# A three-layer graph network with a mixture of experts on one core: dense source tiles of a layer begun in the last slots of the layer before

## The chip, the cores and the metric

The kernel runs on one core of a Trainium2 chip. The metric is the device time of one execution in microseconds (us), less is better. Engines: PE is TensorE (PEld its weight loads), DVE VectorE, ACT ScalarE, POOL GpSimd, SP SyncE, which here only issues DMAs.

## The reference

Three GIN layers over 6250 nodes of 256 features and 106250 edges (self loops among them), then a mixture of eight experts. What matters here is that each layer's aggregation reads the rows that the layer before wrote, for arbitrary sources:

```python
def gin(h, Wa, ba, Wb, bb):
    agg = h + jax.ops.segment_sum(h[src], dst, num_segments=n)
    hid = jax.nn.relu(agg @ Wa + ba)
    return hid @ Wb + bb
h = bn(jax.nn.relu(gin(x, W1a, b1a, W1b, b1b)), g1, be1)
h = bn(jax.nn.relu(gin(h, W2a, b2a, W2b, b2b)), g2, be2)
h = bn(jax.nn.relu(gin(h, W3a, b3a, W3b, b3b)), g3, be3)
```

After that: `x = x + h`, layer norm, gate, dispatch of each token to one expert, two matmuls per expert, the result added to x.

## The kernel before

A layer is called a run: run 0, run 2 and run 3 are the three layers (run 1 is a slow repair that is skipped for these edges). The text calls them the first, second and third layer. In each layer the edges, sorted by destination, are handled in two ways.

**Gathered groups.** A group has 512 edges. A slot `s` of a layer is one group: POOL issues four indirect DMAs (`gather`, line 946, the DMA on line 952), each fetching 128 rows of 2 KB from `h_dram` into one of three slots of the ring `rows`; PE sums them into destination windows (`sum_rows`, lines 1459 and 1461: eight matmuls), ACT copies the sum out, PE transposes it two slots later (`turn_sums`, line 1472), DVE adds it into `agg` (line 1967). A gather of slot s waits until PE has summed slot s-3. The first layer has 142 slots, the others 108.

**Dense tiles.** The edges of the first 100 groups are also held as a matrix of small counts in DRAM (`a8_dram`), built during the first layer. The second and third layers have 3 passes of 50 source tiles each, 150 tiles; a tile (`dense_tile`, matmul on line 1561) is eight matmuls of 512 columns that accumulate in PSUM banks 0 to 3, and DVE evicts after each pass. ACT casts the counts of a tile (`cast_tile`, line 1202). SP loads five tiles at a time, a unit (`load_unit`, lines 733 and 737: 640 KB of counts, 1280 KB of rows), into one of two buffers. Tile t of 150 stands in slot `t * 97 // 150`, so the tiles end in slot 96.

**Blocks of the MLP.** When the 256 nodes of a block have all their sums, PE runs the two matmul steps and a transpose in three successive slots (`mlp_first` lines 1386 and 1389, `mlp_second` line 1400, `mlp_turn` line 1412), ACT applies bias and relu, DVE gathers statistics and splits rows into high and low parts (line 1898), and SP stores the new rows to `h_dram` for the next layer (`store_rows`, line 707). `plan_blocks` gives each block its slot, at least four slots apart. In the second and third layers the last planned block is in slot 115, though the last group is summed in slot 107, and the slot loop has 119 slots. `finish_layer` then does the last two blocks, the second of them short.

**Between layers.** POOL may gather rows of the next layer only when all stores of the last have landed (`rows_out`, `short_out`). SP loads the next layer's first two units after the same wait. After the third layer POOL clears a tile (line 980), which lets SP load x again (lines 687, 689), once SP has issued the degrees of the last planned block (line 716), which wait for PE's steps. The batch norm of the third layer (DVE line 2137, ACT line 1269) and x together start the next stage (DVE line 2183).

Each engine's order is written out by hand as a loop over slots. The core of SP's loop in the second and third layers:

```python
for s in range(SLOTS_END[run]):
    for u in range(2, units_of(run)):
        if tile_slot(run, (u - 1) * UNIT[run]) == s:
            load_unit(run, u)
    if s - 3 in PLAN[run]:
        n = ORDER[run].index(PLAN[run][s - 3])
        if not last:
            store_rows(run, n)
        next_degs(run, n)
```

## Time and profile before

| | us |
|---|---|
| median of 3 runs | 2838.51 (2835.91 to 2842.87) |
| the profiled execution | 2845.76 |
| its span | 2844.0 |
| PE busy | 2344.5 (82% of the span) |
| POOL busy | 1718.3 (60%) |
| DVE, ACT busy | 1315.2 (46%), 1183.0 (42%) |
| mean busy share of the DMA engines | 0.75, 249 GB/s |

Times in the rows are microseconds from the span's start. The first layer's gathers end near 991, the second layer's run from 1018.6 to 1594.9, the third layer's from 1661.3 to 2228.4, and the part after the graph network starts at 2274.5. PE's busy time is no proof that it is the limit: matmul ends are modelled, so what ends a wait decides.

### The profile page before, as it was taken

How to read it: one execution, taken by the hardware profiler on the slowest of the kernel's cores; microseconds unless marked ns; L12 is line 12 of the kernel's file. 1: busy time of each engine (PE TensorE's matmuls, PEld its weight loads, DVE VectorE, ACT ScalarE, POOL GpSimd, SP SyncE). 2: the span in 40 equal slices, each digit the busy share in tenths (PEclk: the TensorE clock that was granted, in tenths of full speed). 3: DMA queues.
4: the chain of work that ended last, by engine and by line, in shares of the span. 5: the costliest groups of instructions: out<-in, count | busy, mean ns of one | idle time of the engine just before them, and what ended most of it. 6: DMA issues, size and time to landing. Idle time of an engine off the chain costs nothing.

```text
span 2844.0 us, 40687 instructions
## 1 busy us (share of the span) xinstructions
PE 2344.5 (82%) x12546; PEld 1902.7 (67%) x12546; DVE 1315.2 (46%) x3010; ACT 1183.0 (42%) x2316; POOL 1718.3 (60%) x1680
## 2 busy tenths in 40 slices
PE   2566877889898678999999678999998773799998
PEld 1344655656676557788787457788787572688887
DVE  5666665667676322222333222222223264476676
ACT  3233544455456233444443133444443241364553
POOL 3777666567677647777677347777777206234344
PEclk8578999899999889999999678999999765899999
DMA  6768999899899879999998369989897564233322
GB/s 210 234 193 241 316 304 298 281 302 317 302 311 334 260 252 329 315 340 334 316 326 277 124 246 328 316 308 313 306 319 237 168 233 138 85 112 104 106 93 45
DMA packets 297896, 708.99 MB, mean 249 GB/s; under 512 B 36035, under 2 KB 151820, under 8 KB 290009
## 3 DMA queue, kind: packets, MB, share of 16 engines
q0 software_dynamic: 123056, 394.64, 42.6%
q1 hardware_dynamic: 172458, 310.22, 31.5%
q8 instruction: 99, 1.62, 0.2%
q10 hardware_dynamic: 2176, 1.63, 0.2%
q14 instruction: 107, 0.88, 0.1%
HBM read 608.89 MB, written 95.15 MB: 248 GB/s over the span
## 4 chain that ended last, share of the span: by engine, by line
PE 46%; issue 5%; DVE 5%; POOL 4%; DMA 2%; ACT 1%; SPq 1%; DVEq 0%; POOLq 0%; ACTq 0%
PE bank L1561 20%; PE bank L1721 5%; PE bank L1459 4%; PE bank L1461 3%; PE bank L1386 3%; PE bank L1400 3%; POOL rows L952 2%; PE bank L1389 2%; PE bank L1699 2%; PE bank L1472 2%; POOL dispatch_dram L989 1%; PE bank L1619 1%; PE bank L1638 1%; DVE hmid_parts L2323 1%; DMA h_late<-h_dram 1%
## 5 line engine op out<-in xcount | busy, mean ns | idle before, releaser
L952 POOL DMA_INDIRECT rows<-h_dram,idx_cols x1432 | 1474.5, 1030 | 662.2 <-issue 414.1
L1561 PE MATMUL bank<-a_late,h_late 128*128 128x512 f32 x2400 | 604.5, 402 | 36.0 <-DMA h_late<-h_dram 30.7
L1561 PEld LDWEIGHTS bank<-a_late,h_late 128*128 128x128 f32 x2400 | 447.4, 191 | 138.0 <-issue 50.1
L1459 PE MATMUL bank<-rows,onehot 128*128 128x256 f32 (+1 forms) x1432 | 412.4, 317 | 144.3 <-issue 97.1
L1967 DVE TENSOR_TENSOR agg<-agg,bank 128x256 f32 x358 | 149.0, 416 | 725.1 <-PE bank L1472 720.6
L1459 PEld LDWEIGHTS bank<-rows,onehot 128*128 128x128 f32 x1432 | 289.4, 202 | 165.8 <-issue 159.7
L1149 ACT COPY partial<-bank 128x256 f32<-128x256 f32 (+1 forms) x358 | 133.5, 373 | 600.5 <-PE bank L1461 600.5
L1461 PE MATMUL bank<-rows,onehot 128*128 128x256 f32 x1432 | 381.8, 296 | 0.0
L1951 DVE TENSOR_TENSOR onehot<-iota,rel_cols 128x512 fp32r<-128x512 f32 x358 | 246.0, 688 | 201.4 <-PE bank L1461 194.8
L1202 ACT CAST a_late<-a_late 128x1024 fp32r<-128x1024 uint8 x300 | 303.4, 1049 | 14.8 <-issue 10.2
L1461 PEld LDWEIGHTS bank<-rows,onehot 128*128 128x128 f32 x1432 | 292.1, 204 | 0.2
L1561 PE MATMUL bank<-a_first,h_first 128*128 128x512 f32 x800 | 227.6, 430 | 57.8 <-DMA h_first<-h_dram 57.5
L1178 ACT ACTIVATE stage<-digit 128x640 uint8<-128x640 int32 x240 | 176.2, 735 | 230.6 <-DVE digit L2027 222.0
L1016 POOL DMA_INDIRECT out_dram<-region,numbers x64 | 84.2, 1316 | 235.8 <-DVE region L2311 202.4
L1561 PEld LDWEIGHTS bank<-a_first,h_first 128*128 128x128 f32 x800 | 156.7, 203 | 93.6 <-issue 42.0
L1721 PE MATMUL bank<-w_parts,hmid_parts 128*128 128x256 f32 (+1 forms) x1536 | 199.7, 289 | 0.0
L2019 DVE TENSOR_SCALAR src_hot<-iota,win_cols 128x640 bf16<-128x640 f16 x480 | 199.2, 437 | 0.0
L1499 PE MATMUL bank<-src_hot,dst_hot 128*128 128x320 bf16 x480 | 152.8, 330 | 51.8 <-ACT agg L1165 31.3
L1721 PEld LDWEIGHTS bank<-w_parts,hmid_parts 128*128 128x128 f32 (+1 forms) x1536 | 190.4, 191 | 1.1 <-issue 0.2
L1386 PE MATMUL bank<-agg,w_gnn 128*128 128x256 f32 x600 | 169.9, 418 | 7.1 <-DVE row_out L1898 7.0
L1699 PE MATMUL bank<-bufT_parts,w_parts 128*128 128x512 f32 (+1 forms) x768 | 174.3, 388 | 0.3 <-DVE bufT_parts L2287 0.3
L1699 PEld LDWEIGHTS bank<-bufT_parts,w_parts 128*128 128x128 f32 x768 | 145.4, 190 | 27.1 <-issue 0.7
(262 smaller groups left out, 3078.2 us busy)
## 6 DMA issues: line engine op xcount, KB each, us to landing
h_late<-h_dram SPq DMA_DIRECT2D x60, 1280.0 KB, 8.0
h_first<-h_dram SPq DMA_DIRECT2D x100, 512.0 KB, 8.4
a_late<-a_dram SPq DMA_DIRECT2D x60, 640.0 KB, 7.9
h_dram<-row_out SPq DMA_DIRECT2D x48, 512.0 KB, 4.8
rows<-h_dram,idx_cols POOLq DMA_INDIRECT x1432
a_dram<-stage SPq DMA_DIRECT2D x12, 1600.0 KB, 8.0
agg<-in_L_ffn_w_dram SPq DMA_DIRECT2D x16, 1024.0 KB, 5.4
a_first<-a_dram SPq DMA_DIRECT2D x100, 128.0 KB, 8.4
```

The costliest lines, as they stand in the source:

```text
L952: pool.indirect_dma_start(row_slot(o)[:, c, 0:2 * D].bitcast(F32), None, h_dram[LAYER_OF[run]], bass.IndirectOffsetOnAxis(ap=idx_cols[:, c ...
L1178: nc.scalar.activation(stage8[:, :, i, w % 2 * P:(w % 2 + 1) * P], digit[:, d % 2, :].rearrange("p (j n) -> p j n", n=P), ACT.Copy, accum_ ...
L1202: nc.scalar.copy(a_of(run)[:, t % A_RING[run], :].rearrange("c (s n) -> c s n", n=NODES_B), a8_of(run)[:, q, :, t % UNIT[run], :]).then_in ...
L1386: ins = pe.matmul(to, wgt(run, 0, k, m), agg[:, k, idx * NODES_B:idx * NODES_B + size], start=(k == 0), stop=(run <= 1 and k == HALVES - 1))
L1459: pe.matmul(to[:, 0:width], onehot[:, o % 2, c, :], row_slot(o)[:, c, D:D + width], start=(c == 0), stop=False)
L1461: ins = pe.matmul(to[:, 0:D], onehot[:, o % 2, c, :], row_slot(o)[:, c, 0:D], start=False, stop=(c == CHUNKS - 1))
L1499: pe.matmul(bank[2][:, 0:QH], marks, hots[:, 0:QH], start=first, stop=last)
L1561: ins = pe.matmul(bank[per_half * m + w][:, :], h_of(run)[:, q, i, part * D + m * P:part * D + (m + 1) * P], a_of(run)[:, t % A_RING[run], ...
L1699: ins = pe.matmul(bank[q % 4][:, 0:cols], w_parts[:, 0, a, k * FF + f * P:k * FF + (f + 1) * P], bufT_parts[:, b, k, n * HALF_T * P:n * HA ...
L1721: ins = pe.matmul(bank[4 + c % 2][0:m, 0:D], hmid_parts[n][:, a, f, at:at + m], w_parts[:, 1, b, f * D:(f + 1) * D], start=(f == 0 and a + ...
L1951: dve.tensor_tensor(onehot[:, o % 2], iota[:, :].unsqueeze(1).to_broadcast([P, CHUNKS, P]), rel_cols[:, col:col + CHUNKS].unsqueeze(2).to_ ...
L2019: dve.tensor_scalar(src_hot[:, n % S_RING, 0:QS], iota16[:, :], win_cols[:, w % 2, 1, k:k + 1], win_cols[:, w % 2, 2, k:k + 1], ALU.is_equ ...
```

## The change

Dense tiles of the second layer begin in the first layer's slot 139, those of the third layer in the second layer's slot 87, one in each slot, and one, one, one and five of them follow between the steps of `finish_layer`. So 13 tiles of the second layer and 31 of the third stand in the layer before; the others fill slots 0 to 84 of their own layer. Blocks from slot 80 on (128 in the first layer) stand three slots apart. The sources' order within a pass changes so that the early tiles use rows that are stored by then, and each load of rows waits for just the stores it needs. SP issues the loads of the last slots ahead of the last two stores. The ring of cast tiles has 6 places for 10, and some buffers move so that the second layer's may be filled during the first. The steps of the short block use banks 4 and 5.

The rules of the order, and what they give:

```diff
-A_RING = (4, 0, 10, 10)
+A_RING = (4, 0, 6, 6)
-DENSE_SLOTS = 97
+DENSE_SLOTS = 85
+BLOCK_SLOTS, LATE_BLOCK_SLOTS, LATE_FROM = 4, 3, (128, 0, 80, 80)
+END_TILES = (1, 1, 1, 5)
+J_ORDER = (2, 3, 0, 1, 4)
...
+def early_from(run):
+    return FLAG_AT + 5 if run == 2 else DENSE_SLOTS + 2
...
+def early_slots(run):
+    if run == 0:
+        return []
+    end = SLOTS_END[before(run)]
+    slots = list(range(early_from(run), end))
+    for k, n in enumerate(END_TILES):
+        slots += [end + k] * n
+    return slots
...
-    return t * DENSE_SLOTS // tiles_of(run)
+    early = len(early_slots(run))
+    return (t - early) * DENSE_SLOTS // (tiles_of(run) - early) if t >= early else -1
...
-            s += 4
+            s += BLOCK_SLOTS if s < LATE_FROM[run] else LATE_BLOCK_SLOTS
```

| | first layer | second | third |
|---|---|---|---|
| slot loop, before | 146 | 119 | 119 |
| slot loop, now | 144 | 110 | 110 |
| last planned block, before | 142 | 115 | 115 |
| last planned block, now | 140 | 104 | 103 |
| dense tiles in the layer's own slots, before | 200 in 34 to 133 | 150 in 0 to 96 | 150 in 0 to 96 |
| now | the same | 137 in 0 to 84 | 119 in 0 to 84 |
| last slots of its passes, before | | 31, 64, 96 | 31, 64, 96 |
| now | | 22, 53, 84 | 12, 48, 84 |

In `load_unit` and at a layer's end on SP and PE:

```diff
                 if run > 2 or old > 0:
                     sp.wait_ge(dense_done, tile_no(run, old))
+                first = j * P * DIGITS
+                if here == run and run > 0:
+                    sp.wait_ge(rows_out, 16 * FULL * run)
+                    sp.wait_ge(short_out, 16 * run)
+                elif run > 0:
+                    blocks, with_short = stored_before(here, range(first, min(first + P * DIGITS, NPAD)))
+                    sp.wait_ge(rows_out, 16 * (FULL * here + blocks))
...
+            def finish_rows(run):
+                for k in range(2):
+                    for r, u in units_in(run, SLOTS_END[run] + k):
+                        load_unit(run, r, u)
+                for n in (FULL - 1, FULL):
+                    if run < RUNS - 1:
+                        store_rows(run, n)
+                        if run > 1:
+                            next_degs(run, n)
+                for k in range(2, len(END_TILES)):
+                    for r, u in units_in(run, SLOTS_END[run] + k):
+                        load_unit(run, r, u)
...
-            def finish_layer(run):
-                for step in (mlp_first, mlp_second, mlp_turn):
+            def finish_layer(run, fast=True):
+                for k, step in enumerate((mlp_first, mlp_second, mlp_turn)):
                     step(run, FULL - 1)
                     step(run, FULL)
+                    if fast:
+                        for tile in tiles_in(run, SLOTS_END[run] + k):
+                            dense_tile(*tile)
+                if fast:
+                    for tile in tiles_in(run, SLOTS_END[run] + 3):
+                        dense_tile(*tile)
```

ACT's `finish_layer` casts those tiles between its steps in the same way. PE's wait for the flag moves from the first layer's end to slot 139.

**PE, end of the second layer.** The steps of the last two blocks (`fm` holds hidden values; `agg,w_gnn` is the first step, `fm,w_gnn` the second, `ident,fm` the transpose). Before:

```order
L1400 MATMUL bank<-fm,w_gnn 128x256 [waits u_ready,hid_ready]
L1400 MATMUL bank<-fm,w_gnn 128x256 x3
L1400 MATMUL bank<-fm,w_gnn 128x128 [waits u_ready,hid_ready]
L1400 MATMUL bank<-fm,w_gnn 128x128 x3
L1412 MATMUL bank<-ident,fm 128x128 [waits u_ready]
L1412 MATMUL bank<-ident,fm 128x128 x3
L1412 MATMUL bank<-ident,fm 128x128 [waits u_ready]
L1412 MATMUL bank<-ident,fm 128x128
L1606 COMPARE_AND_BRANCH
```

and now:

```order
L1641 MATMUL bank<-a_late,h_late 128x512 [waits a_ready]
L1641 MATMUL bank<-a_late,h_late 128x512 x7
L1479 MATMUL bank<-fm,w_gnn 128x256 [waits u_ready,hid_ready]
L1479 MATMUL bank<-fm,w_gnn 128x256 x3
L1479 MATMUL bank<-fm,w_gnn 128x128 [waits u_ready,hid_ready]
L1479 MATMUL bank<-fm,w_gnn 128x128 x3
L1641 MATMUL bank<-a_late,h_late 128x512 [waits a_ready]
L1641 MATMUL bank<-a_late,h_late 128x512 x7
L1491 MATMUL bank<-ident,fm 128x128 [waits u_ready]
L1491 MATMUL bank<-ident,fm 128x128 x3
L1491 MATMUL bank<-ident,fm 128x128 [waits u_ready]
L1491 MATMUL bank<-ident,fm 128x128
```

A tile of eight matmuls now stands ahead of the second step and another ahead of the transposes; six more follow them, the last of which also waits for `h_in0`.

**PE, end of the third layer**, from the transposes of the last two groups (`ident,partial`) on. Before:

```order
L1472 MATMUL bank<-ident,partial 128x128 [waits added,partial_copied]
L1472 MATMUL bank<-ident,partial 128x128
L1386 MATMUL bank<-agg,w_gnn 128x256 [waits deg_in0,hid_ready,added,u_read,evicted,wa_scaled]
L1386 MATMUL bank<-agg,w_gnn 128x256
L1389 MATMUL bank<-late_row,c_row 128x256
L1386 MATMUL bank<-agg,w_gnn 128x256 x2
L1389 MATMUL bank<-late_row,c_row 128x256
L1400 MATMUL bank<-fm,w_gnn 128x256 [waits u_ready,hid_ready]
L1400 MATMUL bank<-fm,w_gnn 128x256 x3
L1386 MATMUL bank<-agg,w_gnn 128x256 [waits hid_ready,deg_in1,u_read,added,wa_scaled]
```

and now:

```order
L1551 MATMUL bank<-ident,partial 128x128 [waits added,partial_copied]
L1551 MATMUL bank<-ident,partial 128x128
L1551 MATMUL bank<-ident,partial 128x128 [waits added,partial_copied]
L1551 MATMUL bank<-ident,partial 128x128
L1465 MATMUL bank<-agg,w_gnn 128x256 [waits hid_ready,u_read,deg_in0,added]
L1465 MATMUL bank<-agg,w_gnn 128x256
L1468 MATMUL bank<-late_row,c_row 128x256
L1465 MATMUL bank<-agg,w_gnn 128x256 x2
L1468 MATMUL bank<-late_row,c_row 128x256
L1465 MATMUL bank<-agg,w_gnn 128x128 [waits u_read,hid_ready,deg_in1]
```

Two planned blocks stood between the last group and the final two; now the final two follow the last group's transpose at once.

**SP, end of the second layer** (`row_out`, `short_row_out` are the rows to store). Before, the stores end the layer:

```order
L707 DMA h_dram2<-row_out_70 128x2x512
L716 DMA late_row<-deg_dram 1x128
L808 UNCONDITIONAL_BRANCH
L707 DMA h_dram2<-row_out_70 128x2x512
L716 DMA late_row<-deg_dram 1x256
L707 DMA h_dram2<-short_row_out_71 128x512
L716 DMA late_row<-deg_dram 1x256
```

and now:

```order
L799 DMA a8_late_53<-a8_dram 128x4x1280
L812 DMA h_late_54<-h_dram2 128x2560
L769 DMA h_dram2<-row_out_70 128x2x512
L778 DMA late_row<-deg_dram 1x128
L769 DMA h_dram2<-row_out_70 128x2x512
L778 DMA late_row<-deg_dram 1x256
L769 DMA h_dram2<-short_row_out_71 128x512
L778 DMA late_row<-deg_dram 1x256
L799 DMA a8_late_53<-a8_dram 128x4x1280
L812 DMA h_late_54<-h_dram2 128x2560
L799 DMA a8_late_53<-a8_dram 128x4x1280
L812 DMA h_late_54<-h_dram2 128x2560
```

Unit loads of the third layer (`a8_late`, `h_late` from `h_dram2`) stand ahead of the last stores, and two more behind the short block's store.

## Rows read from the trace of the kernel before

**Rows 1.** The page's DMA issues: KB each, median us from issue to landing.

```profile
h_late<-h_dram SPq DMA_DIRECT2D x60, 1280.0 KB, 8.0
```

**Rows 2.** Windows: us, busy of each engine, PEclk granted, DMA share, GB/s.

```profile
1018.60:1138.70 120.10, 95.67 (x489) 79.81 (x490) 23.98 (x42) 44.95 (x62) 89.87 (x93) 0.91 0.94 335
1138.70:1543.10 404.40, 397.07 (x2088) 324.95 (x2087) 114.71 (x226) 172.80 (x274) 291.77 (x301) 1.00 0.92 323
...
1594.90:1661.30 66.40, 50.44 (x139) 32.94 (x137) 11.43 (x30) 11.52 (x28) 0.03 (x1) 0.58 0.12 43
1661.30:1779.30 118.00, 96.88 (x478) 81.34 (x479) 24.02 (x42) 43.97 (x62) 89.36 (x93) 0.88 0.95 340
1779.30:2177.80 398.50, 392.46 (x2029) 320.00 (x2029) 103.30 (x209) 163.76 (x259) 296.48 (x300) 1.00 0.89 306
```

**Rows 3.** Timeline of POOL: first gathers of last and first slots, and the memset.

```profile
983.22 1.27 POOL L952 DMA_INDIRECT rows<-h_dram,idx_cols  x1 [0.30 <-PE bank L1461]
...
1018.60 0.96 POOL L952 DMA_INDIRECT rows<-h_dram,idx_cols  x1 [30.36 <-SPq L627]
...
1590.25 0.94 POOL L952 DMA_INDIRECT rows<-h_dram,idx_cols  x1 [0.30 <-issue]
...
1661.30 0.94 POOL L952 DMA_INDIRECT rows<-h_dram,idx_cols  x1 [66.37 <-DMA h_dram<-short_row_out]
...
2223.55 1.14 POOL L952 DMA_INDIRECT rows<-h_dram,idx_cols  x1 [0.30 <-issue]
...
2228.44 0.33 POOL L980 MEMSET region<- 128x256 f32 x1
```

**Rows 4.** Timeline of PE, second layer: one period of four slots.

```profile
1243.11 0.60 PE L1412 MATMUL bank<-ident,fm 128*128 128x128 f32 x4
...
1246.56 3.82 PE L1561 MATMUL bank<-a_late,h_late 128*128 128x512 f32 x16
1250.22 0.38 PE L1472 MATMUL bank<-ident,partial 128*128 128x128 f32 x2
...
1264.36 0.60 PE L1412 MATMUL bank<-ident,fm 128*128 128x128 f32 x4
```

**Rows 5.** Timeline of PE, end of the second layer.

```profile
1639.17 2.05 PE L1386 MATMUL bank<-agg,w_gnn 128*128 128x256 f32 x4 [1.55 <-DVE row_out L1898]
...
1649.20 5.19 PE L1400 MATMUL bank<-fm,w_gnn 128*128 128x256 f32 x16
...
1655.11 0.44 PE L1412 MATMUL bank<-ident,fm 128*128 128x128 f32 x2 [0.28 <-ACT fm L1108]
```

**Rows 6.** Timeline of PE, end of the first layer.

```profile
993.02 0.55 PE L1459 MATMUL bank<-rows,onehot 128*128 128x258 f32 x1 [5.72 <-DMA rows<-h_dram,idx_cols]
...
1004.54 4.52 PE L1386 MATMUL bank<-agg,w_gnn 128*128 128x256 f32 x16 [1.55 <-DVE row_out L1898]
...
1011.72 1.11 PE L1412 MATMUL bank<-ident,fm 128*128 128x128 f32 x6
```

**Rows 7.** The chain of waits, a fourth gather's landing near the third layer's end.

```profile
2222.30 3.69 DMA rows<-h_dram,idx_cols
...
2226.09 0.55 PE bank L1459
...
2228.14 1.71 PE bank L1386 x4
```

**Rows 8.** Timeline of all engines, end of the third layer.

```profile
2251.62 12.55 SPq L687 DMA_DIRECT2D region<-in_x_dram  x7
...
2254.09 1.03 PE L1386 MATMUL bank<-agg,w_gnn 128*128 128x256 f32 x4
...
2259.47 2.88 PE L1400 MATMUL bank<-fm,w_gnn 128*128 128x256 f32 x16
...
2266.99 2.16 ACT L1269 ACTIVATE fm<-agg,bn_w 128x896 f32<-128x896 f32 x2 [0.82 <-DVE bn_w L2148]
...
2274.49 2.21 DVE L2183 TENSOR_TENSOR region<-region,bank 128x512 f32<-128x512 f32 x4 [7.54 <-DMA region<-in_x_dram]
```

More of the change, by code:

```diff
@@ L173, in unit_place, with before @@
     return q, len(range(q, units_of(0), U_RING[0])) + v // U_RING[2] + 1
+def before(run):
+    return 0 if run == 2 else 2
+def early_from(run):
[8 more added lines that the diff above has]
+    return slots
 def tile_slot(run, t):
@@ L178, in tile_slot, with units_in @@
         return DENSE_AT + t * PASS_SLOTS // SRC_TILES
-    return t * DENSE_SLOTS // tiles_of(run)
+    early = len(early_slots(run))
+    assert early < SRC_TILES
+    return (t - early) * DENSE_SLOTS // (tiles_of(run) - early) if t >= early else -1
 def tiles_in(run, s):
-    return [t for t in range(tiles_of(run)) if tile_slot(run, t) == s]
+    tiles = [(run, t) for t in range(tiles_of(run)) if tile_slot(run, t) == s]
+    after = {0: 2, 2: 3}.get(run)
+    if after:
+        tiles += [(after, t) for t, at in enumerate(early_slots(after)) if at == s]
+    return tiles
+def units_in(run, s):
+    units = []
+    if run == 0:
+        if s == DENSE_AT - 2:
+            units += [(0, 0), (0, 1)]
+        units += [(0, u) for u in range(2, units_of(0)) if tile_slot(0, (u - 2) * UNIT[0]) == s]
+    after = {0: 2, 2: 3}.get(run)
+    if after and s == early_from(after) - 2:
+        units += [(after, 0), (after, 1)]
+    for r, t in tiles_in(run, s):
+        if r > 0 and t % UNIT[r] == 0 and 1 <= t // UNIT[r] < units_of(r) - 1:
+            units.append((r, t // UNIT[r] + 1))
+    return units
 def pass_end(run, p):
@@ L800, in _ @@
                 with sp.If(later > 0):
-                    for n in range(FULL - 1):
+                    for n in range(FULL + 1):
                         if not last:
@@ L827, in _ @@
                 sp.end_ifs()
-                for n in (FULL - 1, FULL):
-                    if not last:
-                        store_rows(run, n)
-                        next_degs(run, n)
             def keep_batch(i, whole):
@@ L1220, in fast_later @@
                         scale_wa(run)
-                    for t in tiles_in(run, s + 1):
-                        cast_tile(run, t)
+                    for tile in tiles_in(run, s + 1):
+                        cast_tile(*tile)
                     if 0 < s <= slots_of(run):
@@ L1225, in fast_later @@
                     mlp_steps(run, s)
[L1227 to L1228 removed]
+            def finish_layer(run, fast=True):
+                for k, step in enumerate((mlp_hid, mlp_u, mlp_rows_hi)):
                     step(run, FULL - 1)
                     step(run, FULL)
+                    if fast:
+                        for tile in tiles_in(run, SLOTS_END[run] + k + 1):
+                            cast_tile(*tile)
                 act.wait_ge(bn_var, run + 1)
@@ L1572, in fast_later @@
                     mlp_steps(run, s)
-                    for t in tiles_in(run, s):
-                        dense_tile(run, t)
+                    for tile in tiles_in(run, s):
+                        dense_tile(*tile)
                     if 2 <= s < slots_of(run) + 2:
```

107 lines of the change are left out of this document (60 added, 47 removed).

## The prediction, as recorded before the run

> **What bounds the kernel now.** I read the windows first. In the second layer's slots 23 to 97 PE is busy 397 of 404 us, and in the third layer's 392 of 398.5 [rows 2]. That would make PE the limit. But in slots 0 to 22, where no block of the MLP stands, PE is busy only 96.9 of 118.0 us in the third layer and the pace is 118.0 / 23 = 5.13 us a slot. POOL's timeline says why: a gather keeps POOL 0.94 to 0.95 us and 0.30 us of issue stand before the next [rows 3], so four cost at least 4 x 1.25 = 5.0 us. The layers' gathers thus have a floor of 5.13 us a slot, and PE's own pace in the middle, 404.4 / 75 = 5.39 and 398.5 / 75 = 5.31 us, is only 0.2 to 0.3 above it.
>
> The larger losses are at the ends. Between the first gather of the last slot and the first of the next layer lie 1018.60 - 983.22 = 35.4 us after the first layer, but 1661.30 - 1590.25 = 71.1 us after the second [rows 3]. PE is busy there, at a mean granted clock of 0.58, so mostly at the lower of its two levels (1.2, not 2.4 GHz), and POOL does nothing [rows 2]. The second layer has three planned blocks from slot 107 on, after or beside the last group, then the final two. After the third layer 2274.49 - 2223.55 = 50.9 us pass until x and the normed rows are added [rows 3, 8].
>
> So what counts is when the last group lands, what PE still has to do then, and how near each layer comes to 5.13 us a slot. I price these.
>
> **Unit prices.** Two tiles take 1250.22 - 1246.56 = 3.66 us, 1.83 each. A period of four slots takes 1264.36 - 1243.11 = 21.25 us, with six tiles (11.0); four groups and one block are the other 10.3 [rows 4]. A group's sum can begin 3.75 + 3.8 = 7.6 us after its first gather: three more gathers at 1.25, then 2226.09 - 2222.30 [rows 7]. From the last transpose's end (1655.11 + 0.44) to the next gather: 5.8 us, splitting and storing [rows 3, 5].
>
> **A, first to second layer: +2 us.** The last planned block moves from slot 142 to 140, so its three steps, and the waits between them, leave the stretch from 993.02 to 1004.54. In come two tiles before the final blocks and two between their steps. Now: sum from 993.0 at the half rate to 994.9 or so (2228.14 - 2226.09 = 2.05 for eight matmuls there [rows 7]), transposes 1.4, two tiles 3.7, copy and add 1.5, first steps 4.5, tile 1.8, second steps 2.9 [rows 8], tile 1.8, transposes 1.1: about 1014, against 1011.72 + 1.11 = 1012.8 [rows 6]. With parts of it at half rate I take +2. Bounds: -3, if ACT's and DVE's waits are hidden behind the tiles; +10, if all four tiles cost double and the sum lands late. The other tiles of the end (six) follow the last transpose and lie beside the store and the gathers' landing: 5.8 + 7.6 = 13.4 us of cover for 11.0. Were that cover gone, PE would start slot 0 late by what is left, but the ring of three slots bears some 6 us of lateness.
>
> **B, second layer: 0 us.** 137 tiles in 85 slots are 1.61 a slot, 6.45 in four: 11.8 + 10.3 = 22.1 us, 5.52 a slot in slots 23 to 84, against 5.39: 62 x 0.13 = +8. Of it some 5 are absorbed: PE may fall behind POOL from 7.6 us to about three slots before POOL must wait. In slots 85 to 107 there is one tile and a third of a block in each, under the floor by the same prices: 13 slots gain 5.39 - 5.13 = 0.26 each, -3. Slots 0 to 22 took 120.1 us and the third layer's 118.0 [rows 2]: with PE ready when the first group lands, -2. The sum is -2; for evictions that now come while PE is behind I take 0, bounds -6 and +8.
>
> **C, third layer: -12 us.** 119 tiles in 85 slots are 5.6 in four: 10.2 + 10.3 = 20.5 us, 5.13 a slot, exactly the gathers' floor (and this layer has no transposes of blocks). From slot 23 to 97 I take 5.15 instead of 5.31: 75 x 0.16 = 12. Before and behind nothing changes. Bounds: -16 (5.10), -3 (the jitter of unequal slots keeps the old pace nearly).
>
> **D, second to third layer: -35 us.** The three late blocks are done by slot 106. Left after the last gather's start: 7.6 to the sum, sum 1.0, two tiles 3.7, transposes 0.8, copy and add 1.5, first steps of the final two 5.4 (2259.47 - 2254.09 [rows 8]; at the lower clock 1649.20 - 1639.17 = 10.0 [rows 5]), tile 1.8, second steps 2.9 (5.2 at the lower clock), tile 1.8, transposes 1.1, and 5.8 to the gather: 33.4 us, all at the full clock. With everything of PE at the lower clock it would be 48. PE is busier here than before, so I stay near the first: 36, for 71.1 before. Bounds -38 and -23. The last early tile waits for a unit whose load SP issues only behind the short block's store; it lands 8 us later [rows 1], that is after the gathers have begun. That tile will stall PE a few us, but the first group lands 7.6 us after the gathers' start anyway, so I price it at nothing within the bounds; without that cover it costs up to 6 us at the third layer's start.
>
> **E, third layer to the next stage: -21 us.** SP's x loads waited for the last planned block's first step (2251.62, 23 us after the memset at 2228.44 [rows 3, 8]). That block is now in slot 103, so the memset, 4.9 us after the last slot's first gather, releases them: 4.9 + 12.6 to issue + 10.3 to land and add = 27.8 us. The other path: 7.6, sum 2.0, transposes and adds 3, then 2266.99 - 2254.09 = 12.9 to the norm and 3 to the first transposes: 28.5. The two arrive together; I take 30 instead of 50.9. Bounds -23 and -12 (PE at its lower clock).
>
> Waits added on SP (rows stored) find stores of ten slots ago; PE's flag wait at slot 139 comes two slots after DVE sets it; A_RING 6 still holds more than the two tiles that ACT casts ahead. I price these at zero; behind each stand the sums and through them the gathers.
>
> **The sum:** 2 + 0 - 12 - 35 - 21 = -66 us. The profiled execution is 2845.76 (span 2844.0), so 2780 for it; the median of runs, 7.3 lower, gives 2838.5 - 66 = **2772.5**.
>
> Two rules to weigh. First, mean clock 0.58 stood in the stretch after the second layer, whose steps wait for ACT and DVE in turn [rows 2]. The Trainium skill, "TensorE: Matmul & The Clock Gate", section "Why this matters for your kernels", tells authors to leave no idle gaps between bursts, or the engine falls to its half rate; by it the tiles between the steps would hold the full clock, and D would be 33.4 instead of 36. Second, the last sum of the first layer began 9.8 us after its first gather, not 7.6, PE waiting 5.72 us for rows [rows 3, 6]. The same skill, "DMA: Bandwidth & Descriptors", section "Queues, rings and completion order", says that each DMA engine takes turns, packet by packet, among the queues with work; by it the unit loads that now run in the last slots delay the last landing, and A and D would each be about 2 us worse.
>
> **Rivals.**
> 1. *The layer ends stay at the low clock and the tiles lengthen them.* For it: clock 0.58 now. Against: more work per slot there. A +10, D -23, E -12, the rest as above: -37, 2801. Chance 0.13.
> 2. *All goes at its best:* A -3, B -6, C -16, D -38, E -23 = -86; half-way there is 2760. Chance 0.09.
> 3. *The early tiles do not run early,* because their loads are held behind the last stores: 44 tiles x 1.83 = 81 us return, less some 30 of idle time at the two starts: -15, 2823. Against: the order shows their loads ahead of the stores. Chance 0.04.
> 4. *Slower: late unit loads stop PE in the last slots.* A tile that waits for its unit holds back the sum queued behind it, and after three slots the gathers. Nine units serve the 44 early tiles; a load that is issued only when its tile is due costs 8.0 us [rows 1]: 72 us, above the 66 gained: 2845. It decides from 7.3 us a unit, and is slower beyond the bound from 8.3. Against: five tiles at one a slot give the load 25 us. Chance 0.04, mostly near or beyond the bound.
>
> My forecast has 0.70. What a measurement can tell from no change is about 0.3%, 8.5 us. Faster 0.93; same 0.03; slower 0.04. The range takes in the first two rivals and most of the bounds: 2757 to 2802.
>
> **What would show it.** Right: 35 to 38 us between the last slot's and the next layer's first gather after both layers; 5.1 to 5.2 us a slot in the third layer; the x loads right behind the memset; about 30 us from the last slot's first gather to the first add. Wrong: PE tiles with long waits for `h_late` in slots 87 to 107, a clock near 0.6 between the layers, or a third layer still at 5.3 us a slot, which would mean that neither PE nor POOL alone set its pace.

## The result and the profile after

The changed kernel takes 2812.5 us (median of 8 runs, 2807.5 to 2827.3), the kernel before 2836.2 in the runs beside it: ratio 0.9925, 95% interval 0.9903 to 0.9947. That is 21 us by the ratio (24 by the medians), not 66, and outside the range. The profiled execution is 2825.4 (span 2823.7), 12.9 above its own median; that of the kernel before is 2845.8, 9.5 above its own. Single executions differ by that much, so the experiments below add a second profile of each kernel.

These are windows of the changed kernel: the second layer's slots 0 to 22, 23 to 84 and 85 to 107, the transition, and the third layer's same three (columns as in [rows 2]: us, busy of PE, PEld, DVE, ACT, POOL, PEclk, DMA share, GB/s):

```profile
1012.70:1132.80 120.10, 100.22 (x509) 82.92 (x508) 23.95 (x42) 46.00 (x63) 89.17 (x93) 0.94 0.92 324
1132.80:1479.30 346.50, 341.11 (x1777) 278.69 (x1775) 97.42 (x192) 149.62 (x235) 244.09 (x248) 1.00 0.91 317
1479.30:1609.60 130.30, 118.93 (x561) 92.59 (x562) 37.05 (x76) 43.62 (x79) 86.73 (x89) 0.90 0.84 285
1609.60:1644.20 34.60, 33.87 (x174) 27.35 (x173) 9.20 (x22) 15.88 (x27) 4.13 (x5) 1.00 0.44 143
1644.20:1771.90 127.70, 109.49 (x515) 87.43 (x514) 27.34 (x53) 44.54 (x67) 88.87 (x93) 0.91 0.86 301
1771.90:2103.70 331.80, 316.11 (x1615) 255.92 (x1614) 86.25 (x176) 128.00 (x206) 246.31 (x249) 0.98 0.86 294
2103.70:2217.50 113.80, 86.83 (x370) 64.78 (x368) 34.23 (x70) 20.26 (x51) 86.97 (x89) 0.76 0.71 203
```

The same three parts before were 120.1, 334.5 and 117.1 us in the second layer, 118.0, 330.8 and 113.5 in the third (from the first gathers of the same slots). POOL's timeline gives the ends of the layers, to be read beside [rows 3]:

```profile
972.89 1.28 POOL L1027 DMA_INDIRECT rows<-h_dram,idx_cols  x1 [1.27 <-PE bank L1540]
...
1012.65 0.96 POOL L1027 DMA_INDIRECT rows<-h_dram,idx_cols  x1 [34.57 <-SPq L689]
...
1609.56 1.27 POOL L1027 DMA_INDIRECT rows<-h_dram,idx_cols  x1 [1.24 <-PE bank L1540]
...
1644.15 0.94 POOL L1027 DMA_INDIRECT rows<-h_dram,idx_cols  x1 [29.55 <-DMA h_dram<-short_row_out]
...
2217.49 1.00 POOL L1027 DMA_INDIRECT rows<-h_dram,idx_cols  x1 [0.30 <-issue]
...
2222.24 0.33 POOL L1055 MEMSET region<- 128x256 f32 x1
```

| part | before | now | difference | forecast |
|---|---|---|---|---|
| first layer, to the last slot's first gather | 983.2 | 972.9 | -10.3 | 0 |
| A, first to second layer | 35.4 | 39.8 | +4.4 | +2 |
| B, second layer | 571.7 | 596.9 | +25.2 | 0 |
| D, second to third layer | 71.1 | 34.6 | -36.5 | -35 |
| C, third layer | 562.3 | 573.3 | +11.0 | -12 |
| E, last slot's first gather to first add | 50.9 | 38.0 | -12.9 | -21 |
| the rest | 569.5 | 568.3 | -1.2 | 0 |
| span | 2844.0 | 2823.7 | -20.3 | -66 |

The transition D came out as worked; the layers' insides did not. Three places show why. In the second layer each of the seven blocks of slots 86 to 104 has its first step wait for DVE. This is PE's timeline of one of them (start, duration, engine and line, operation, idle before and releaser):

```profile
1511.98 0.38 PE L1551 MATMUL bank<-ident,partial 128*128 128x128 f32 x2
...
1514.89 1.10 PE L1465 MATMUL bank<-agg,w_gnn 128*128 128x256 f32 x4 [1.58 <-DVE row_out L1992]
...
1516.55 1.57 PE L1465 MATMUL bank<-agg,w_gnn 128*128 128x256 f32 x4
...
1519.19 3.78 PE L1641 MATMUL bank<-a_late,h_late 128*128 128x512 f32 x8
```

and DVE's at the same time:

```profile
1512.61 0.42 DVE L2061 TENSOR_TENSOR agg<-agg,bank 128x256 f32 x1 [2.03 <-PE bank L1551]
1512.94 0.74 DVE L1984 BATCH_NORM_STATS2 bn_st<-fm 128x6 f32<-128x256 f32 x2
1513.61 0.55 DVE L1985 COPY agg<-fm 128x512 f32<-128x512 f32 x1
1514.08 0.67 DVE L1992 TENSOR_TENSOR row_out<-bank,row_out 128x512 fp32r<-128x512 f32 x1
```

DVE adds the sums, then takes the stats and the copy, and only then splits the rows for which PE's next first step waits: a block's transposes and the next block's first step use the same PSUM bank, and they are now in neighbouring slots. And behind the idle time PE gets slower: the tile at 1519.19 takes 3.78 us, twice the 1.83 of [rows 4]. PE's waits over these slots:

```profile
PE bank L1465 <- DVE row_out L1992: 9.3, 7, 1.6
```

The second place is the third layer's slot 15, where PE had all but caught up with the gathers. PE first, then POOL three slots on:

```profile
1731.20 0.35 PE L1538 MATMUL bank<-rows,onehot 128*128 128x256 f32 x1 [1.97 <-issue]
...
1734.12 1.22 PE L1468 MATMUL bank<-late_row,c_row 1*128 1x256 f32 x2
...
1738.42 5.77 PE L1641 MATMUL bank<-a_late,h_late 128*128 128x512 f32 x16
```

```profile
1745.63 1.28 POOL L1027 DMA_INDIRECT rows<-h_dram,idx_cols  x1 [6.59 <-PE bank L1540]
```

Two tiles take 5.77 us for 3.82 [rows 4], the step before them about twice its time, and POOL, three slots ahead, waits 6.6 us for a free place. The same happens at 1903.56 (6.03 us idle, then 6.23 for two tiles).

The third place is the start of the third layer, where the last early tile and two tiles of slot 0 stand ahead of the first sum:

```profile
1649.92 3.49 PE L1641 MATMUL bank<-a_late,h_late 128*128 128x512 f32 x8 [2.52 <-DMA h_late<-h_dram]
1656.34 5.47 PE L1641 MATMUL bank<-a_late,h_late 128*128 128x512 f32 x16 [2.94 <-issue]
1661.65 0.28 PE L1538 MATMUL bank<-rows,onehot 128*128 128x256 f32 x1
```

The first sum begins 17.5 us after the first gather (1644.15), where it began 14.3 after it before. With a ring of three, POOL then waits: from slot 2's first gather to slot 3's pass 8.8 us, 5.6 before.

### The profile page after: what moved, and what is told of

Same layout as the page of the kernel before. It is cut to its first block and busy times, and to the rows that moved or that the text cites. A ratio compares the mean times of both kernels' runs of the same rounds, so it can differ in the third digit from the quotient of the medians.

```text
span 2823.7 us, 40805 instructions
## 1 busy us (share of the span) xinstructions
PE 2346.9 (83%) x12546; PEld 1897.8 (67%) x12546; DVE 1312.8 (46%) x3010; ACT 1184.0 (42%) x2316; POOL 1732.7 (61%) x1680
## 5 line engine op out<-in xcount | busy, mean ns | idle before, releaser
L1641 PE MATMUL bank<-a_late,h_late 128*128 128x512 f32 x2400 | 618.6, 407 | 21.8 <-issue 10.9
L1641 PEld LDWEIGHTS bank<-a_late,h_late 128*128 128x128 f32 x2400 | 452.1, 194 | 129.5 <-issue 32.9
L1641 PE MATMUL bank<-a_first,h_first 128*128 128x512 f32 x800 | 223.0, 423 | 52.8 <-DMA h_first<-h_dram 52.1
L1465 PE MATMUL bank<-agg,w_gnn 128*128 128x256 f32 x600 | 170.7, 418 | 16.1 <-DVE row_out L1992 12.9
```

Source lines behind the costliest of these rows:

```text
L1465: ins = pe.matmul(to, wgt(run, 0, k, m), agg[:, k, idx * NODES_B:idx * NODES_B + size], start=(k == 0), stop=(run <= 1 and k == HALVES - 1))
L1641: ins = pe.matmul(bank[per_half * m + w][:, :], h_of(run)[:, q, i, part * D + m * P:part * D + (m + 1) * P], a_of(run)[:, t % A_RING[run], ...
```

## The experiments

Rows of the table are profiles of single executions, in us between first gathers; "E" as above; the time is the median of the runs, the ratio that to the kernel before in the same round (its median was 2836.2 to 2842.9). The times of e13 and e14 are of one execution each.

| kernel | A | second layer: 0-22, 23-84, 85-107 | D | third layer: 0-22, 23-84, 85-107 | E | time | ratio to before |
|---|---|---|---|---|---|---|---|
| before | 35.4 | 120.1, 334.5, 117.1 | 71.1 | 118.0, 330.8, 113.5 | 50.9 | 2836.2 | |
| before, e14 | 32.9 | 121.2, 336.6, 116.5 | 69.0 | 118.8, 335.6, 115.2 | 45.6 | 2834.7 | |
| changed | 39.8 | 120.1, 346.6, 130.3 | 34.6 | 127.7, 331.8, 113.8 | 38.0 | 2812.5 | 0.9925 |
| changed, e13 | 39.9 | 121.2, 348.6, 122.7 | 34.6 | 123.7, 328.5, 111.5 | 38.5 | 2817.1 | |
| e1 | 40.0 | 118.1, 348.4, 125.6 | 34.6 | 122.8, 326.9, 113.5 | 37.6 | 2810.4 | 0.9897 |
| e2 | 40.6 | 119.8, 348.8, 129.9 | 34.9 | 122.8, 322.6, 113.3 | 37.9 | 2809.7 | 0.9892 |
| e3 | 39.3 | 119.0, 350.6, 113.5 | 34.4 | 122.4, 322.2, 113.3 | 36.9 | 2800.5 | 0.9863 |
| e4 | 27.9 | 122.2, 334.2, 129.1 | 52.8 | 118.2, 335.3, 115.9 | 39.3 | 2822.4 | 0.9958 |
| e5 | 40.8 | 121.1, 347.1, 117.0 | 53.7 | 127.0, 328.5, 111.8 | 37.7 | 2832.0 | 0.9961 |
| e6 | 38.7 | 119.6, 349.2, 113.0 | 34.3 | 123.1, 327.6, 112.5 | 37.6 | 2795.0 | 0.9829 |
| e7 | 39.8 | 121.3, 337.1, 113.0 | 38.2 | 124.8, 326.5, 113.2 | 37.8 | 2796.6 | 0.9840 |
| e8 | 35.4 | 122.1, 338.3, 116.0 | 61.6 | 119.2, 332.4, 113.7 | 46.2 | 2827.9 | 0.9961 |
| e9 | 39.6 | 119.6, 351.1, 113.2 | 34.4 | 124.0, 322.0, 112.1 | 34.4 | 2800.3 | 0.9846 |
| e10 | 30.2 | 117.0, 361.5, 117.1 | 34.6 | 122.5, 326.4, 111.6 | 38.0 | 2802.2 | 0.9854 |
| e11 | 38.5 | 121.3, 338.7, 118.7 | 38.2 | 127.6, 336.9, 113.4 | 35.0 | 2800.8 | 0.9855 |
| e12 | 37.5 | 120.7, 348.8, 113.5 | 34.1 | 124.6, 320.2, 113.0 | 30.0 | 2789.8 | 0.9823 |

The theory was that PE's idle times cost twice: once as waits, once as steps and tiles at the 1.2 GHz level behind them. The rivals: the unit loads beside the gathers; too much work in the last slots.

**e1, fillers in the third layer.**

```diff
+                after(pe, partial_copied, o)
+                if run == 3 and (8 <= s < 15 or 40 <= s < 47):
+                    for _ in range(8):
+                        pe.matmul(to[:, 0:D], onehot[:, o % 2, 0, :], onehot[:, o % 2, 0:2, :].rearrange("p c n -> p (c n)"),
+                                  start=True, stop=True)
                 pe.wait_ge(landed[o % RING], 16 * CHUNKS * (o // RING + 1))
```

> Eight matmuls of one-hot by one-hot, whose sums the group then overwrites, stand ahead of the landing wait in the third layer's slots 8 to 14 and 40 to 46, some 1 us each slot: PE has no long idle time there. Theory (PE that waits for landings drops to its 1.2 GHz level, and each time the first step and two tiles behind it, 8 us too long, hold the gathers back): the gather steps of 11.3 and 10.2 us at slots 18 and 50 go, the third layer from first to last slot's first gather falls from 573.3 to about 560, the kernel to about 2800. Rival (landings late because of the unit loads set the pace; the clock only follows): the layer stays at 570 to 576, the kernel at 2812. Second rival (the fillers only add work): 580 and 2820.

The third layer took 563.2 us and the two long steps were gone. But so they were in e13, the changed kernel itself; both have one step of 9 us at slot 81 instead. The median fell by only 2 us. This is inconclusive: it filled waits that are there in one execution and not in the next.

**e2, thin loads.**

```diff
+                if here == 3:
+                    size = 1
-                sp.dma_start(h_of(run)[:, q].bitcast(F32),
+                sp.dma_start(h_of(run)[:, q, 0:size].bitcast(F32),
```

> In the third layer each load of a unit's rows fetches one of its five sources' rows instead of five (256 KB, not 1280), so the tiles there compute with old rows; instructions and waits are the same. Rival of the clock theory (unit loads beside the gathers delay landings and lengthen the gathers themselves): gathers at 5.0 to 5.1 us a slot, third layer 545 to 555 instead of 573.3, kernel about 2788. Theory of the clock alone: PE still runs ahead and idles, its clock still falls once or twice, the layer comes out at 560 to 573, the kernel between 2800 and 2812.

The third layer took 558.7 us, as e3's 557.8 with full loads, and the kernel 2809.7. In slots 23 to 84 the DMA engines moved 248 GB/s for e3's 304, and the pace was the same, 322.6 / 62 = 5.20 us. The rival of the loads would have given 2788; it falls for the loads of rows. The counts, 640 KB a unit, were still loaded in full.

**e3, the split first.**

```diff
-                    mlp_keep(run, order.index(plan[s - 2]))
                     mlp_rows(run, order.index(plan[s - 2]))
+                    mlp_keep(run, order.index(plan[s - 2]))
```

> DVE takes mlp_rows ahead of mlp_keep in a block's third slot, so PE's first step, which waits 1.45 us for it in each of the seven late blocks of the second layer, waits less. Theory (this wait lies on PE's path, PE being the bound there): slots 85 to 107 of the second layer fall from 130.3 to about 121 us, the kernel by 8 to 10 to about 2803. Rival (PE's busy time of 118.9 us and its clock set the stretch, the wait moves elsewhere): 127 or more, the kernel by 0 to 3.

Windows of e3 in the second layer's slots 23 to 84 and 85 to 107, and PE's waits in the latter:

```profile
1139.10:1489.70 350.60, 345.27 (x1787) 281.78 (x1785) 97.48 (x192) 149.58 (x235) 244.28 (x249) 0.99 0.91 314
1489.70:1603.20 113.50, 106.35 (x560) 84.68 (x560) 37.23 (x76) 43.73 (x79) 86.34 (x88) 1.00 0.93 324
```

```profile
PE bank L1465 <- DVE row_out L1992: 2.3, 5, 0.5
```

The wait falls from 9.3 to 2.3 us, and the stretch from 130.3 to 113.5, 16.8 us: the other 9.8 came back with the clock, 1.00 instead of 0.90, which shows as 12.6 us less busy time (106.35 for 118.93) for the same matmuls. Against the changed kernel's second profile (122.7 us, clock 0.96) the stretch gains 9.2. Four profiles with the old order (changed, e13, e1, e2) have 122.7 to 130.3 us there, four with the split first and nothing else changed there (e3, e6, e9, e12) 113.0 to 113.5; e7, e10 and e11, whose tiles and blocks stand elsewhere, have 113.0 to 118.7. 113.5 is POOL's floor (22 x 5.13 = 113), the number that the forecast had used. The kernel's median is 12 us lower by two lines in another order. The intervals of e3 and the changed kernel still touch (0.9806 to 0.9920 and 0.9903 to 0.9947); those of e6 and e7, which have the same edit and more, lie wholly below the latter. The rival of too much work falls too.

**e4, only the late blocks three apart.**

```diff
-            s += 4
+            s += 4 if s < (128, 0, 80, 80)[run] else 3
```

> The kernel before with its late blocks three slots apart (from slot 128 in the first layer, 80 in the later ones) and nothing else: the slot loops end at 144, 114 and 114, last blocks in 140, 110, 110. Theory: one of the three late blocks moves ahead of the last group where no tile stands beside it (slots 97 to 107) and costs nothing there, so second to third layer 71 to about 60 us, third layer's end 51 to about 42: the kernel 16 to 20 us below the one before, about 2818. Rival (three slots apart costs in the interior what it gives at the end): slots 85 to 107 take 8 to 12 us more in each later layer, kernel within 5 us of the one before.

Its window of slots 85 to 107 of the second layer:

```profile
1461.00:1590.00 129.00, 117.66 (x540) 92.08 (x540) 36.33 (x72) 39.63 (x72) 86.34 (x88) 0.86 0.78 250
```

D fell by 18 us, A by 7.5, E by 12; and slots 85 to 107 lengthened by 12, though no tile stands there from slot 97 on. PE's first steps wait 5.9 us for the split in them, in four waits; in the kernel before none does. So the distance of three slots makes the wait, with or without early tiles. The time, 2822.4, lies between theory and rival.

**e5, the blocks four apart again.**

```diff
-BLOCK_SLOTS, LATE_BLOCK_SLOTS, LATE_FROM = 4, 3, (128, 0, 80, 80)
+BLOCK_SLOTS, LATE_BLOCK_SLOTS, LATE_FROM = 4, 3, (128, 0, 200, 200)
```

> The changed kernel with its later layers' blocks four slots apart again and the early tiles kept (36 of them now; blocks at 103, 107, 111 and 101, 105, 109; slot loops end at 115 and 113). Theory (three slots apart is what makes the first step wait for the rows' split, 1.45 us a block, with falls of the clock behind it): slots 85 to 107 of the second layer about 116 us instead of 130.3; second to third layer about 52 instead of 34.6, the third layer's end about 45 instead of 38; the kernel at 2815 to 2822, near the changed one. Rival (PE simply has too much work there, one tile and the blocks a slot): 126 us or more in that stretch, the kernel at 2830 or more.

Its windows of slots 85 to 107 and of D:

```profile
1495.30:1612.30 117.00, 100.84 (x525) 81.51 (x526) 34.68 (x68) 40.40 (x72) 86.37 (x88) 0.96 0.89 307
1612.30:1666.00 53.70, 51.76 (x248) 40.26 (x247) 12.04 (x29) 23.84 (x39) 3.78 (x4) 1.00 0.47 151
```

Both as expected. E stayed at 37.7 where 45 was expected. At 2832.0 the time is above what the theory gave; the profiled first layer is also 13 us longer than in the changed kernel, with the same program there. Three slots apart are worth 19 us in D and cost 6 to 13 in the second layer, as long as the split comes last. By the ratios, e4 (the distance alone) gains 12 us and e5 (the early tiles alone) 11; the changed kernel has both, and 21.

**e6, fillers at the third layer's end,** on top of e3: e1's lines with `run == 3 and s >= 96`, 12 matmuls, 24 in slot 107.

> On top of e3's order on DVE, 12 matmuls whose sums the group overwrites stand ahead of each landing wait in the third layer's slots 96 to 106 and 24 in slot 107, where PE has no tiles and idles 2 us a slot. Theory (PE's idle time ahead is why the last two blocks' steps run at the 1.2 GHz level): first and second steps behind the last group take about 8 us instead of the 15.5 of the changed kernel's profile, last gather to first add 38 falls to about 30, the kernel 6 to 8 us below e3, about 2793. Rival (the steps are slow because they wait for ACT and DVE in turn, whatever came before): no change from e3, 2800. Second rival (fillers delay the sums): 2 to 4 us slower than e3.

In slots 96 to 106 the granted clock rose from 0.78 (e3) to 1.00, but the last blocks' first steps still began with 2.07 us for four matmuls, and E stayed at 37.6, where 30 was expected: between the 24 fillers and the last group's landing PE idled again, 2.8 us. The median, 2795.0, is 5 below e3, about the spread between runs.

**e7, tiles spread wider,** e3 with `DENSE_SLOTS = 91`.

> On top of e3, a layer's own tiles fill slots 0 to 90 (85 in the change), and the next layer's begin in slot 93: 25 early tiles of the third layer, not 31. Theory (slots 23 to 84 of the second layer are bound by PE at 1.61 tiles a slot: 348 to 351 us): with 1.51 a slot that stretch takes about 336, slots 85 to 107 stay near 114, the third layer stays at 557 to 563 since PE has slack there: the kernel 8 to 12 us below e3, about 2790. Rival (DMA load or the gathers hold the stretch): 345 or more, the kernel as e3 or a little slower.

Its window of the second layer's slots 23 to 84:

```profile
1135.20:1472.30 337.10, 332.00 (x1720) 270.02 (x1719) 97.05 (x191) 143.40 (x230) 242.59 (x249) 0.98 0.93 323
```

Slots 23 to 84 took 337.1 us instead of 350.6, as expected; PE is busy 98% of it in both. D took 38.2, 4 more, and the third layer 564.5, 7 more, so 3 us of the 13.5 are left, 4 in the medians. How the tiles are split between the layers was not what held the kernel back.

**e8, the split first in the kernel before.** The edit of e3.

> The kernel before with the rows' split ahead of the stats and the copy on DVE, and nothing else. Theory (with blocks four slots apart the first step finds the split long done): no change, within 4 us of the kernel before. Rival (the split is late for other waiters too, the stores or ACT's next copy): 8 us or more faster.

The theory missed: ratio 0.9961 (0.9931 to 0.9991), and D 61.6 instead of 71.1 and 69.0. Blocks inside the layer don't wait for the split, but three first steps in D do. Their waits fell only from 5.5 to 4.5 us; the one of [rows 5] is still 1.55. The rest of D's gain is in PE's busy time, 43.7 us for 51.2 and 49.2 with the same 140 matmuls, at a clock of 0.74 for 0.57 and 0.65. That the edit raised the clock is not shown by one profile. In the changed kernel no planned block is left there, and e3 gains nothing in D.

**e9, fillers in every wait of the end,** on top of e6:

```diff
+            def fill(n):
+                for _ in range(n):
+                    pe.matmul(bank[0][:, 0:D], w_gnn[:, LAYER_OF[3], 1, 0, 0:P], w_gnn[:, LAYER_OF[3], 1, 0, :],
+                              start=True, stop=True)
...
-                    for _ in range(24 if s == 107 else 12):
+                    for _ in range(38 if s == 107 else 12):
...
+                    if run == 3 and s == slots_of(run) + 1:
+                        fill(4)
...
+                if run == 3:
+                    fill(4)
                 pe.wait_ge(added, group_no(run, slots_of(run)))
...
                     finish_layer(run)
+                    if run == 3:
+                        fill(24)
```

> As e6, and the matmuls nobody reads now also stand in the waits that were left: 38 ahead of the last group's landing, 4 ahead of its transposes, 4 behind them, 24 between the last second step and the turns of the normed rows. Theory (it takes an unbroken stretch of PE work to hold the 2.4 GHz level; in e6 the one wait left ahead of the last sum let it fall): the first steps of the last two blocks take about 5.4 us and not 10, the second steps 2.9 and not 5.5, last gather to first add about 31 us instead of 38: the kernel 7 us below e6, about 2788. Rival (these steps run slowly whatever PE did before, as they wait for ACT and DVE): 38 us again or, with the fillers in the way, 39 to 41.

The steps came out at the high clock (1.03 us for four matmuls, second steps 2.88), E at 34.4 and not 31: the 24 fillers took 10.5 us, where the turns of the normed rows had begun after 7.2 in e3. The time, 2800.3, is that of e3.

**e10, no early tiles for the second layer,** e3 with `return []` in `early_slots` for run 2 as well.

> On top of e3, the second layer has no early tiles (all 150 in its slots 0 to 84, 1.76 a slot); the third layer's are kept. Theory (PE binds the second layer; the 13 early tiles are worth their time there but lengthen the end of the first layer by the four between the steps): first to second layer about 28 us instead of 39, slots 23 to 85 of the second layer 351 rises by 13 x 62/85 x 1.83 = 17 us, slots 0 to 23 by 0 to 7: the kernel 6 to 14 us above e3. Rival (the early tiles of the second layer gain nothing): within 4 us of e3 or faster.

A took 30.2 for 39.3, the second layer 595.7 for 583.1. The 13 early tiles gain 3.5 us net in the profiles and 2 in the medians, nearly nothing, as the rival had it. Part of what they cost is an order on SP, as A below shows.

**e11, e7 and e9 together.**

> e7 and e9 together: the rows' split first on DVE, own tiles in slots 0 to 90, the fillers at the third layer's end. Theory: the gains add up (4 us of e7, 5 to 12 of the fillers): 2784 to 2790, which beats the kernel before by 50 and the changed one by 25. Rival (PE's clock in the third layer falls more often with fewer early tiles, or the fillers hold up the end): 2795 to 2800.

The gains did not add up: 2800.8, with four steps of 9 to 11 us behind slot 2 in the third layer of its profiled execution (578.0 us).

**e12, the fillers cut to their waits:** 32, 2, 2 and 14 in place of e9's 38, 4, 4 and 24.

> e9 with the fillers cut to the waits that its profile shows: 32 ahead of the last group, 2 and 2 around its transposes, 14 and not 24 ahead of the turns of the normed rows, where 24 had run 3.3 us past the point at which these could begin. Theory: last gather to first add 30 to 31 us (34.4 in e9, 36.9 in e3), steps at 2.4 GHz as in e9, the kernel 6 us below e3 and 3 to 4 below e9: 2793 to 2796. Rival (the clock falls again in the gaps left open): 36 to 38 us there and the time of e3, 2800.

End of the third layer, first in the changed kernel (window, then PE and DVE):

```profile
2217.50:2255.45 37.95, 22.37 (x68) 16.42 (x69) 6.05 (x19) 6.04 (x13) 4.16 (x5) 0.54 0.67 207
```

```profile
2231.79 2.07 PE L1465 MATMUL bank<-agg,w_gnn 128*128 128x256 f32 x4 [0.73 <-DVE agg L2061]
...
2241.84 5.49 PE L1479 MATMUL bank<-fm,w_gnn 128*128 128x256 f32 x16
...
2255.45 0.69 DVE L2278 TENSOR_TENSOR region<-region,bank 128x512 f32<-128x512 f32 x1 [3.82 <-PE bank L1713]
```

and in e12:

```profile
2185.60:2215.60 30.00, 26.46 (x158) 21.99 (x157) 6.48 (x19) 6.40 (x14) 4.19 (x5) 1.00 0.85 263
```

```profile
2199.28 1.13 PE L1465 MATMUL bank<-agg,w_gnn 128*128 128x256 f32 x4
...
2204.76 2.89 PE L1479 MATMUL bank<-fm,w_gnn 128*128 128x256 f32 x16
...
2215.60 0.69 DVE L2293 TENSOR_TENSOR region<-region,bank 128x512 f32<-128x512 f32 x1 [3.37 <-PE bank L1728]
```

E is 30.0 us, clock 1.00 for 0.54, first steps 5.5 us (2199.28 to 2204.76) for 10.05. The kernel, 2789.8 (ratio 0.9823, 0.9794 to 0.9851), beats the one before by 50 us and is 23 below the changed one's median, clear of its interval. Against e3 the intervals overlap: what the fillers gain is shown in E, not in the time.

**e13 and e14, the two kernels once more.**

> The changed kernel, one more profiled execution. Theory (the two falls of PE's clock that made the third layer 573.3 us belong to that execution; e3's third layer, with the same program, took 557.8): 557 to 566 us from the third layer's first to its last slot. The second layer again 595 to 599 and its slots 85 to 107 128 to 131, as the waits for the split are in the program. Rival (they belong to the kernel): third layer 570 to 576 with steps over 10 us near slots 17 and 49.

> The kernel before, one more profiled execution. Theory (the first layer's 10.7 us up to slot 118 are of the execution): 746 to 750 us from slot 0 to 118 instead of 757.2, second layer 571 to 576, third 562 to 565, span 2830 to 2835. Rival (the other order of sources or places of buffers speeds up the first layer): 755 to 759 again.

The changed kernel's third layer took 563.7 us, so the two falls in slots 15 and 47 belong to the first profile. They are not of the change either: e14, the kernel before, has a step of 10.0 us at slot 33. Its second layer took 592.5, and slots 85 to 107 122.7, less than expected: the waits for the split are the same (8.7 us), the clock was 0.96 and not 0.90. The waits are in the program, how often the clock falls behind them is not. The kernel before took 752.2 us to slot 118 of the first layer, where 746 to 750 was expected. With e4 and e8 (746.0 and 738.9, the same program up to there but for e8's order on DVE) and the changed kernel's 746.7 and 751.0, the 10 us between the first two profiles are not shown to come from the change. Its third layer was 569.6.

## Why the prediction was wrong, step by step

The span missed the forecast by 46 us in the first pair of profiles (before and changed) and by 48 in the second (e14 and e13): B by 25 and 18, C by 23 and 6, E by 8 and 14, A by 2 and 5.

**B, the second layer, is the step that failed first:** 0 was forecast, +25.2 and +18.3 measured. Two terms of it failed. (1) "In slots 85 to 107 there is one tile and a third of a block in each, under the floor by the same prices." The prices were right; the floor was reached in e3. What I had left out is the wait between the blocks: I priced the change's new waits on SP, the flag and the ring of cast tiles at zero and never asked what the old wait for the rows' split does at three slots. [Rows 5] had shown it, 1.55 us. It cost 6 to 13 us against the stretch of before, 9 to 17 against e3. (2) Slots 23 to 84 took 12 more, not 3. Before, they hold 96 tiles and 15 blocks, now 99 and 16, as the block in slot 27 is new. The three tiles are 5.5 us. PE also waits for two evictions instead of one, 5.3 us for 2.7, where I took 0. The remaining 4 or so are an estimate of the block. I had +8 from the period and took 5 off for PE falling behind POOL. Nothing was absorbed: POOL waited 34.7 us for PE there, 18.3 before. e7 confirms PE as the bound.

**C, the third layer:** -12 forecast, +11.0 and -5.9 measured in the pairs. Seven profiles have this order of tiles and blocks in the third layer (changed, e3, e6, e9, e10, e12, e13; three of them with fillers near its end): 557.8 to 573.3, mean 562.0. Before's 562.3 and 569.6 and e8's 565.4 have a mean of 565.8, so it is -4. Two terms failed. (1) The pace in slots 23 to 84 is 5.16 to 5.35 us, 5.25 in the mean, not 5.15. PE near POOL's pace idles, and its clock falls now and then, which the forecast did not price. (2) Slots 0 to 22 take 122 to 128 us, not 118: "before and behind nothing changes" was wrong. Most of it is the start. The forecast had the last early tile stall PE and priced that "at nothing", as "the first group lands 7.6 us after the gathers' start anyway", with up to 6 us if that cover failed. It failed: in the kernels with early tiles of the third layer the first sum begins 17.5 to 19.2 us after the first gather, in those without (before, e4, e8, e14) 14.2 to 14.3, and slot 2 takes 8.8 to 10.3 us for 5.3 to 5.7. "A third layer still at 5.3 us a slot" was named as what would make it wrong: 573.3 / 107 = 5.36, and 5.27 in e13.

**E, the third layer's end:** -21 forecast, -12.9 and -7.1 measured. The mechanism was right: the x loads are released by the memset (2222.60 behind 2222.24), and the other path ends last. But its steps were priced at the full clock and ran at 0.54, the bound of -12 that I had given; the second pair lies beyond it, as e14's E was 45.6. e12, at full clock, has my 30 us, in part by luck: its last sum began 10.3 us after the slot's first gather, not 7.6, and what follows was shorter than priced. In the changed kernel it was 9.6, after 4.8 us of waiting for these rows. The x loads run beside them there; whether they made them late is not tested.

**D, the second to the third layer:** -35 forecast, -36.5 and -34.4 measured, all steps at clock 1.00, where the tiles stand between them. Its first term was too low here as well: the last sum began 9.8 us after the slot's first gather, not 7.6. The 36 left room for a lower clock, and that room covered it. The steps:

```profile
1625.39 1.13 PE L1465 MATMUL bank<-agg,w_gnn 128*128 128x256 f32 x4 [0.73 <-DVE agg L2061]
...
1632.83 2.78 PE L1479 MATMUL bank<-fm,w_gnn 128*128 128x256 f32 x16
```

**A:** +2 forecast, +4.4 and +7.0 measured. In the first pair there are two parts. The transposes end 31.3 us after the last slot's first gather, for 29.6 before, and the short block's store is issued 1.9 us later by the same count. It lands 3.4 us after its issue, as before, but the gathers begin 6.8 us after it, for 4.4. Between the landing and the first gather lie 3.4 us instead of 1.0. SP's rows show what stands between:

```profile
1005.85 0.46 SPq L769 DMA_DIRECT2D h_dram<-short_row_out  x1
...
1009.91 0.33 SPq L812 DMA_DIRECT2D h_late<-h_dram  x1
1011.79 0.55 SPq L778 DMA_DIRECT2D late_row<-deg_dram  x2
```

POOL's first gather was released by SP (`SPq L689` above): SP adds the counts of the skipped run 1, for which POOL waits, and in its order it now does so behind the load of a unit's rows. Every kernel with early tiles of the second layer has these 3.4 to 3.5 us; before, e4, e8, e14 and e10, which has none of these tiles, have 1.0. "Waits added on SP" were priced at zero for their own length; the step that failed is what stands behind them in SP's order. Between the second and third layer no such signal stands there, and the first gather follows the landing by 0.9 us before and now.

**The two rules.** Of the clock, D ran at 1.00 with its gaps filled and E at 0.54 with them open. The Trainium skill, "TensorE: Matmul & The Clock Gate", section "Why this matters for your kernels", warns of idle gaps between bursts of matmuls, behind which TensorE is back at its half rate. The trace agrees, and e9 and e12 show it by filling the gaps. I used it for D alone, where it helped the change; in E and in the second layer's late slots it spoke against it. Of the queues, the same skill, "DMA: Bandwidth & Descriptors", section "Queues, rings and completion order", has each DMA engine take turns among the queues with work, and by it I had the unit loads delay the last landing and cost A and D 2 us each. In A the last sum began 14.6 us after the slot's first gather for 9.8 before, but not because of a landing: PE was busy with steps and tiles until then, and waited for no rows. A's second part, above, is an order on SP. In D the last sum began at 9.8 us, for 12.2 before. So no run here shows that sharing the queues cost these two ends time.

**The rivals.** The first, layer ends that stay at the low clock, gave E -12, as it came in the first pair, and was wrong for D. None was about the insides of the layers, where most of the miss lies; The 21 us lay nearest to rival 3, by luck: its early tiles do run early.

Still open: why the clock falls in one execution at a wait that it survives in the next, why PE idles at the third layer's start where the trace shows no releaser, and what sets 5.2 us a slot where POOL hardly waits for PE (2.9 us in 62 slots of e3), as e2 excludes the loads of rows.

## What to carry to other kernels

When steps are moved closer, look for the existing wait with the least slack between them and order the waited-for engine's work so that what is waited for comes first; here two lines on DVE were worth 12 us. Look also at what stands in an engine's order between a landing and the signal that passes it on; a load put there cost 2.5 us. Price an idle PE as the wait and as the slower work that may follow it: 7 us of waits removed gave 17 us against one profile, 9 against another. And profile both kernels twice before reading differences of 10 us.

## What the hardware showed that was not expected

Matmuls whose results nobody reads, put into waits of 0.7 to 7.2 us, made the useful ones behind them twice as fast: four of the first step took 1.13 us for 2.07, and the end of the layer was 7 us shorter than in e3 (e12). With 2.8 us left open ahead of the last sum the steps stayed slow (e6); with 1.7 left open there they did not (e12). In the second layer's slots 85 to 107 the clock does not follow from the length of the waits alone: seven waits for the split of at most 1.6 us, 9.3 in all, went with a mean clock of 0.90; six of at most 1.4, 8.7 in all, with 0.96 in the next execution; and e3, where one other idle time is 2.0 us long, had 1.00.
